# One ring of four PSUM banks for turned probabilities and small products, in a hand-ordered transformer block

## Chip, cores, metric

One core of one Trainium2 chip. The metric is the device time of one execution in microseconds (us), the median of a few runs.

## What is computed

The input is 4 batches of 512 rows of 256 features. A pre-norm attention layer is followed by a pre-norm layer that moves four features of each row; both add to their input.

```python
h = layernorm(x)
q, k, v = h @ Wq + bq, h @ Wk + bk, h @ Wv + bv      # four heads of 64
weights = softmax(q @ k.T / 2)                       # 512x512 for each batch and head
x1 = x + layernorm((weights @ v) @ Wo + bo)
y = layernorm(layernorm(x1)) * gamma + beta
tile = the best of 64 tiles, from the signs of y     # per row; a tile is 4 neighbouring features
mn, mx = least and greatest chosen feature over all 2048 rows, for each tile
u = (chosen features - mn) / (mx - mn)               # clipped, looked up in a spline table of 16 steps
out = x1 + layernorm(layernorm(x1) with the spline's value added to the four chosen features)
```

The extremes of a tile go over all rows, so nothing of the last part can begin before the last row's tile is known.

## The kernel before

The engines run five fixed instruction streams that wait for one another by semaphores. The streams are generated from one list of slots. Work on attention is cut into 64 units: unit g is one head and one block of 128 rows; four units (the heads) make a row block, 16 row blocks the whole. In slot g the kernel emits for unit g: on TensorE the scores (`score_pair`, two units at a time in every second slot, banks `psS`, three), on VectorE the negated row maximum (`row_max`), on ScalarE the exponential with the row sum (`exp`). Four slots later (`TURN`) TensorE turns the 128x512 probabilities by four transposes into a bank of `psT` (two banks) and ScalarE or VectorE copies them to `probsT`: `on_dve` gives VectorE units 1, 2, 7, 9 and 11 of each 16. Six slots later (`WEIGH`) TensorE multiplies them with V into `psV` (`weighted_pair`). Weights and the values that they multiply are split in a high and a low part (`_hi`, `_lo`), so that a projection is three products: hi·lo, lo·hi, hi·hi (`parts`).

All other products are "fills": the turned inputs (`xt0`, `xt1`), the projections (`q0`, `k0`, `q1`, `k1`, `va`, `vb`), and for each group of two row blocks (the last two groups have one) the output projection (`o`), the turned second input (`yt`), the keys of the tiles (`key`), the turned one-hot (`oht`) and the gathered table rows (`ga`). They share two banks `psX` in the order of emission: a fill waits until the fill two before it has been copied out. `PREPS`, `POSTS`, `X_STEPS` and `START` are lists written out by hand that say in which slot each fill and each step on VectorE, ScalarE and GpSimd is emitted; each engine works through its own stream in that order.

At the start, `x_statistics` and `x_scale` find mean and scale of the first 512 rows (statistics by VectorE, the power -1/2 by GpSimd, for all four row blocks at once); `x_norm_of` normalizes; `turn_xn` turns. `low_part` makes the low parts of the weights. TensorE first runs `WARM_UP` = 30 transposes of the identity without use, and `WARM_BETWEEN` = 12 ahead of the first projection.

Per group, `choose` finds the one-hot of the best tile and `far` (a huge number with either sign); `extremes` folds the group's least and negated greatest feature into `acc`, by one `scalar_tensor_tensor` for each row block and side. After the last group `acc` is turned and reduced, and the lookup and the output rows follow on VectorE, ScalarE and GpSimd, with eight stores.

Of the kernel before, what the change touches and what calls it, by code (L numbers as in the profile page):

```python
# [14 lines left out]
P = 128  # L15
# [5 lines left out]
UB = H * T  # L21
# [14 lines left out]
N_LATE = 4  # L36
LAST_FEW = 2
# [4 lines left out]
WARM_UP = 30  # L42
WARM_BETWEEN = 12
# [3 lines left out]
TURN = 4  # L47
WEIGH = 6
NS, NT2, NX = 3, 2, 2
# [7 lines left out]
    {"feats": 2, "feats_low": 3, "o": 5, "stats": 6, "residual": 8, "x1_stats": 10, "yn": 11, "yt": 15, "key": 17,  # L57
     "oht": 18, "ga": 20, "picked": 19, "later": 20, "extremes": 21},
    {"feats": 0, "feats_low": 2, "o": 4, "stats": 6, "residual": 7, "x1_stats": 8, "yn": 9, "yt": 14, "key": 15,
     "oht": 18, "ga": 20, "picked": 18, "later": 23, "extremes": 21},  # L60
    {"feats": 1, "feats_low": 3, "o": 4, "stats": 6, "residual": 8, "x1_stats": 10, "yn": 13, "yt": 15, "key": 16,
     "oht": 17, "ga": 20, "picked": 18, "later": 22, "extremes": 22},
    {"feats": 0, "feats_low": 2, "o": 3, "stats": 5, "residual": 6, "x1_stats": 9, "yn": 11, "yt": 14, "key": 16,
     "oht": 17, "ga": 19, "picked": 18, "later": 21, "extremes": 20},
    {"feats": 1, "feats_low": 2, "o": 3, "stats": 4, "residual": 6, "x1_stats": 7, "yn": 8, "yt": 9, "key": 11,
     "oht": 12, "ga": 13, "picked": 13, "later": 15, "extremes": 18},
    {"feats": 0, "feats_low": 1, "o": 2, "stats": 3, "residual": 6, "x1_stats": 7, "yn": 10, "yt": 12, "key": 14,
     "oht": 16, "ga": 17, "picked": 17, "later": 17, "extremes": 20},
    {"feats": 0, "feats_low": 0, "o": 2, "stats": 3, "residual": 5, "x1_stats": 6, "yn": 7, "yt": 8, "key": 11,
     "oht": 12, "ga": 16, "picked": 14, "later": 17, "extremes": 18},  # L70
    {"feats": 0, "feats_low": 0, "o": 2, "stats": 3, "residual": 5, "x1_stats": 5, "yn": 7, "yt": 7, "key": 8,
     "oht": 9, "ga": 13, "picked": 12, "later": 12, "extremes": 17},
    {"feats": 0, "feats_low": 1, "o": 2, "stats": 3, "residual": 4, "x1_stats": 6, "yn": 7, "yt": 10, "key": 11,
     "oht": 14, "ga": 16, "picked": 15, "later": 15, "extremes": 17},
]
PREPS = [
# [4 lines left out]
]  # L81
X_STEPS = [
    [-17, -15, -13],
    [-15, -14, -13],
    [-21, -19, -18],
    [-22, -22, -18],
]
RECIP = 2
START = {"low_q": -13, "low_k": -13, "low_v": -9, "low_o": 6, "biases": -13, "table": 0, "route_signs": -1,
         "slope_signs": -1, "route": 1, "high_o": 3}  # L90


def base_slot(j):

    n, size = GROUPS[j]
    return (n + size) * H - 1 + WEIGH
# [16 lines left out]
ORDER = {(name, i): at for at, (_, name, i) in enumerate(FILLS)}  # L113


def all_steps():
# [7 lines left out]
    for b in range(NB):  # L124
        first, second, norm = X_STEPS[b]
        steps += [(UB * b + first, "x_stats0", b), (UB * b + second, "x_stats1", b)]
        steps += [(UB * b + norm, "x_norm0", b), (UB * b + norm, "x_norm1", b)]
# [16 lines left out]
def bank_of(name, i):  # L144
    return ORDER[name, i] % NX
# [1077 lines left out]
```

## Time and profile before

| | |
|---|---|
| median of 3 runs | 226.93 us (226.73 to 226.94) |
| the profiled execution's own time | 226.88 us |
| its span, first to last instruction | 225.0 us |
| busy in the span: TensorE, VectorE, ScalarE, GpSimd | 185.1, 175.1, 125.2, 73.1 us |

The time is 1.9 us more than the span. PE is TensorE's matmuls, DVE VectorE, ACT ScalarE, POOL GpSimd, SP the queue that issues most DMAs. Starts are counted from the span's start. A busy TensorE is not TensorE at its peak, since a matmul's shown duration overlaps the next.

### The profile page before, as it was taken

To read this page: it belongs to the slowest core of one execution; us is meant where nothing else is said; L and a number is where in the kernel's file an instruction comes from. 1 tells how busy PE (TensorE), PEld (TensorE's weight loads), DVE (VectorE), ACT (ScalarE), POOL (GpSimd) and SP (SyncE) were. 2 spreads that over 40 slices of the span, in tenths; PEclk is the share of its full clock that TensorE was granted. 3 is DMA by queue.
4 is the path that set the end of the run, shared out by engine and by line. 5 is a ranking of instruction groups with operands and counts; after the bars stand their busy time and mean duration, and the time that the engine had idled before them with its cause. 6 is when DMAs were issued, how large, how long until landed. Compare 5 with 4: busy or idle time off the path is not lost.

```text
span 225.0 us, 4611 instructions
## 1 busy us (share of the span) xinstructions
PE 185.1 (82%) x1585; PEld 145.8 (65%) x1585; DVE 175.1 (78%) x472; ACT 125.2 (56%) x291; POOL 73.1 (32%) x183
## 2 busy tenths in 40 slices
PE   2998769999999999989999999999988888783000
PEld 2976547778787778767767867877667766562000
DVE  2546885578858959985797879799798879977885
ACT  2345352865767676773857675799646863120073
POOL 0220200002002213317132545184376565254180
PEclk9999979999999999999999999999999999799555
DMA  5842000000000000000000000000000000000018
GB/s 153 226 173 93 3 1 0 3 1 0 3 0 3 0 3 0 1 1 4 3 0 0 3 0 0 4 1 3 0 0 3 0 3 3 0 3 0 0 54 319
DMA packets 5175, 6.01 MB, mean 27 GB/s; under 512 B 2081, under 2 KB 3489, under 8 KB 5153
## 3 DMA queue, kind: packets, MB, share of 16 engines
q1 hardware_dynamic: 4464, 5.56, 7.2%
q10 hardware_dynamic: 688, 0.17, 0.4%
q8 instruction: 13, 0.21, 0.4%
q14 instruction: 10, 0.07, 0.1%
HBM read 3.63 MB, written 2.10 MB: 25 GB/s over the span
## 4 chain that ended last, share of the span: by engine, by line
PE 53%; DVE 24%; ACT 7%; issue 5%; POOL 5%; DMA 3%; SPq 1%; DVEq 0%; ACTq 0%; POOLq 0%
PE psV L1125 11%; PE psT L1110 10%; PE psS L1092 8%; PE psX L998 6%; PE psX L1000 5%; PE psX L999 5%; DMA wv<-in_L_attn_Wv 3%; DVE nmax L685 2%; DVE rows_b L954 2%; PE psV L1031 2%; PE psT L1156 2%; ACT probsT L564 2%; DVE G L891 2%; DVE nsl L778 1%; ACT probs L557 1%
## 5 line engine op out<-in xcount | busy, mean ns | idle before, releaser
L557 ACT ACTIVATE probs<-psS,nmax 128x512 f32<-128x512 f32 x64 | 44.3, 692 | 43.9 <-DVE nmax L685 43.8
L685 DVE TENSOR_REDUCE nmax<-psS 128x1 f32<-128x512 f32 x64 | 43.1, 681 | 12.5 <-PE psS L1092 12.2
L1125 PE MATMUL psV<-probsT,V 128*64 128x128 f32 x512 | 35.0, 278 | 3.3 <-ACT probsT L564 1.4
L1110 PE MATMUL psT<-cst,probs 128*128 128x128 f32 x256 | 37.6, 279 | 0.0
L1125 PEld LDWEIGHTS psV<-probsT,V 128*64 128x64 f32 x512 | 27.6, 136 | 14.7 <-issue 9.7
L1110 PEld LDWEIGHTS psT<-cst,probs 128*128 128x128 f32 x256 | 28.7, 142 | 3.4 <-issue 3.1
L564 ACT COPY probsT<-psT 128x512 f32<-128x512 f32 x44 | 25.7, 585 | 6.5 <-PE psT L1110 5.6
L440 POOL COPY rwide<-rrec 128x256 f32<-128x256 f32 x16 | 6.9, 434 | 54.9 <-DVE rrec L696 54.9
L1156 PE MATMUL psT<-cst 128*128 128x128 f32 x103 | 18.1, 332 | 4.3 <-DMA cst<-in_shape_constants 4.3
L1156 PEld LDWEIGHTS psT<-cst 128*128 128x128 f32 x103 | 15.0, 173 | 5.0 <-DMA cst<-in_shape_constants 4.3
L1092 PE MATMUL psS<-k_lo,q_hi 64*128 64x512 f32 x64 | 16.2, 496 | 1.2 <-DVE k_lo L670 0.9
L692 DVE COPY probsT<-psT 128x512 f32<-128x512 f32 x20 | 13.7, 686 | 3.2 <-PE psT L1110 3.1
L615 ACT ACTIVATE rows_b<-x,c 128x256 f32<-128x256 f32 x12 | 6.1, 588 | 14.7 <-DVE c L941 14.7
L430 POOL TENSOR_TENSOR pick<-yn,onehot 128x256 f32<-128x256 f32 x16 | 10.2, 654 | 12.0 <-DVE onehot L768 11.9
L1092 PE MATMUL psS<-k_hi,q_hi 64*128 64x512 f32 x64 | 13.0, 392 | 0.0
L1092 PE MATMUL psS<-k_hi,q_lo 64*128 64x512 f32 x64 | 13.0, 392 | 0.0
L557 ACT ACTIVATION_READ_ACCUMULATOR probs<-psS,nmax 128x1 f32 x64 | 12.6, 197 | 0.0
L534 ACT ACTIVATE signT<-psX,gbT 128x256 bf16<-128x256 f32 (+1 forms) x18 | 8.8, 543 | 4.9 <-PE psX L1047 4.8
L998 PE MATMUL psX<-wo_lo,featsT_hi 128*128 128x256 f32 x32 | 9.7, 304 | 1.5 <-ACT signT L534 0.7
L1092 PEld LDWEIGHTS psS<-k_lo,q_hi 64*128 64x128 f32 x64 | 6.2, 183 | 7.3 <-ACT probs L557 2.3
L670 DVE SCALAR_TENSOR_TENSOR q_lo<-psX,bias_qk,q_hi 128x512 fp32r<-128x512 f32 x8 | 6.0, 746 | 5.5 <-ACT q_hi L500 5.5
L998 PE MATMUL psX<-wv_lo,xnT_hi 128*128 128x256 f32 x32 | 9.6, 301 | 0.0
(168 smaller groups left out, 428.2 us busy)
## 6 DMA issues: line engine op xcount, KB each, us to landing
out_dram<-rows_b SPq DMA_DIRECT2D x8, 256.0 KB, 2.2
x_in<-in_L_attn_x SPq DMA_DIRECT2D x3, 512.0 KB, 3.1
x_in<-in_L_attn_x SPq DMA_DIRECT2D x2, 256.0 KB, 3.6
wq<-in_L_attn_Wq SPq DMA_DIRECT2D x1, 256.0 KB, 5.3
wk<-in_L_attn_Wk SPq DMA_DIRECT2D x1, 256.0 KB, 5.6
wv<-in_L_attn_Wv SPq DMA_DIRECT2D x1, 256.0 KB, 5.8
wo<-in_L_attn_Wo SPq DMA_DIRECT2D x1, 256.0 KB, 5.6
cst<-in_shape_constants ACTq DMA_DIRECT2D x1, 160.0 KB, 3.5
```

The source lines that it names most:

```text
L430: ins = pool.tensor_tensor(pick[:, j % 2, i, :].rearrange("p (n j) -> p n j", j=DS), yn[:, j % 2, i, :].rearrange("p (n j) -> p n j", j=DS ...
L557: act.activation(probs[:, g % NP, :], psS[g % NS][:], ACT.Exp, bias=nmax[:, g % 8:g % 8 + 1], scale=1.0, accum_out=rsum[:, n % 4, h:h + 1] ...
L564: act.copy(probsT[:, g % NP, :], psT[g % NT2][:]).then_inc(turned_act, 1)
L685: dve.tensor_reduce(nmax[:, g % 8:g % 8 + 1], psS[g % NS][:], AX.X, ALU.max, negate=True).then_inc(max_ready, 1)
L692: dve.tensor_copy(probsT[:, g % NP, :], psT[g % NT2][:]).then_inc(turned_dve, 1)
L998: pe.matmul(out, a_hi, b_lo, start=first, stop=False)
L999: pe.matmul(out, a_lo, b_hi, start=False, stop=False)
L1000: return pe.matmul(out, a_hi, b_hi, start=False, stop=last)
L1092: ins = pe.matmul(psS[(g + i) % NS][:], q[rows, b % 2, m, qs], k[rows, b % 2, m, :], start=(k is k_lo), stop=(q is q_hi and k is k_hi))
L1110: ins = pe.transpose(psT[g % NT2][:, k * P:(k + 1) * P], probs[:, g % NP, k * P:(k + 1) * P], ident)
L1125: ins = pe.matmul(psV[DH * i:DH * i + DH, m * P:(m + 1) * P], V[:, b % 2, k, cols], probsT[:, (g + i) % NP, k * P:(k + 1) * P], start=(k = ...
L1156: pe.transpose(psT[0][:, 0:P], ident, ident)
```

## The change

- **Banks.** `psT` and its two banks are gone; `psX` has four (`NR`). Turned probabilities and fills use them in one order of emission (`USES`): each waits until the use four before it has been copied out (`await_bank`).
- **Copies.** `on_dve` is false for all units: ScalarE copies all 64 turned tiles.
- **Slots of a unit.** `UNIT` says per stage which slot of a row block its four units take. Scores and maxima stay; of four units the exponentials come in slots 0, 2, 2, 4, the transposes in 3, 5, 5, 7, the weighted products in 6 and 8. `FIRST_UNIT` holds other ones for the first row block.
- **First rows by halves.** Statistics, scale, normalization and transposes of a batch each work and signal by two row blocks. A projection of q or k does both products with the inputs' high part first, the low part last.
- **Start.** ScalarE's queue loads the identity alone (64 KB); the rest of the constants and both bias vectors go to SP's queue, the biases ahead of Wv. The high part of Wv moves to a slot of its own on ScalarE (`high_v`, ahead of the copies of `xt0`). `WARM_UP` 18, `WARM_BETWEEN` 15. VectorE normalizes ahead of the low parts of the weights.
- **Extremes by additions.** ScalarE makes `far` from the one-hot (0 or 1e38) next to its copy of `oht`; VectorE adds the group's values to it (`cand`) and takes one minimum into `acc`, which holds both row blocks of a group; they are folded once, after the last group of two.
- **Keys.** The tie-breaking product of a group is one matmul, no longer one for each row block.
- **Lists.** `POSTS`, `PREPS`, `X_STEPS` and `START` are new.

```diff
-TURN = 4
-WEIGH = 6
-NS, NT2, NX = 3, 2, 2
+NS, NR = 3, 4
+LAST_PAIR = max(j for j, (_, size) in enumerate(GROUPS) if size == 2)
...
 PREPS = [
-    {"xt0": -12, "xt1": -11, "q0": -10, "k0": -9, "q1": -8, "k1": 0, "va": 1, "vb": 3},
-    {"xt0": -12, "xt1": -12, "q0": -11, "k0": -9, "q1": -9, "k1": -7, "va": -3, "vb": -1},
...
+    {"xt0": -10, "xt1": -8, "q0": -6, "k0": -6, "q1": -5, "k1": 0, "va": -3, "vb": 0},
+    {"xt0": -13, "xt1": -11, "q0": -9, "k0": -7, "q1": -5, "k1": -3, "va": -5, "vb": -3},
...
 X_STEPS = [
-    [-17, -15, -13],
-    [-15, -14, -13],
...
+    [-19, -19, -14, -13],
+    [-18, -15, -14, -14],
...
-START = {"low_q": -13, "low_k": -13, "low_v": -9, "low_o": 6, "biases": -13, "table": 0, "route_signs": -1,
-         "slope_signs": -1, "route": 1, "high_o": 3}
+START = {"low_q": -11, "low_k": -11, "low_v": -7, "low_o": 7, "high_v": -17, "biases": -12, "table": 1,
+         "route_signs": -3, "slope_signs": -1, "route": 9, "high_o": 1}
+UNIT = {"score": (0, 0, 2, 2), "max": (0, 1, 2, 3), "exp": (0, 2, 2, 4),
+        "turn": (3, 5, 5, 7), "weigh": (6, 6, 8, 8)}
+FIRST_UNIT = {"score": (0, 0, 2, 2), "max": (0, 0, 2, 4), "exp": (2, 2, 2, 4),
+              "turn": (3, 4, 7, 7), "weigh": (8, 8, 8, 8)}
+WARM_UP = 18
+WARM_BETWEEN = 15
...
+def all_uses():
+
+    uses = []
+    for s in SLOTS:
+        uses += [("turn", g) for g in units_at("turn", s)] + fills_at(s)
+    return uses
...
 def on_dve(g):
 
-    return g % 16 in (1, 2, 7, 9, 11)
+    return False
...
-            for n, w in (("q", wq), ("k", wk), ("v", wv)):
+            for n, w in (("q", wq), ("k", wk)):
                 sp.dma_start(W[n][:], w.rearrange("(c p) n -> p c n", p=P)).then_inc(w_loaded[n], 16)
+            with nc.allow_non_contiguous_dma(reason="256 biases, one to a partition"):
+                for i, v in enumerate((bq, bk)):
+                    sp.dma_start(bqk[:, i, :], v.rearrange("(c p) -> p c", p=P)).then_inc(bqk_loaded, 16)
+            sp.dma_start(W["v"][:], wv.rearrange("(c p) n -> p c n", p=P)).then_inc(w_loaded["v"], 16)
+            sp.dma_start(cst[:, P:CW], consts[:, P:CW]).then_inc(consts_loaded, 16)
...
+            def not_chosen(j):
+
+                n, size = GROUPS[j]
+                act.wait_ge(onehot_ready, j + 1)
+                if j >= 2:
+                    act.wait_ge(cand_ready, j - 1)
+                act.activation(far[:, j % 2, 0:size, :], onehot[:, n:n + size, :], ACT.Identity, bias=far_off[:, 0:1],
+                               scale=-FAR).then_inc(far_ready, 1)
...
-                for t in range(size):
-                    for e in range(2):
-                        ins = dve.scalar_tensor_tensor(out=acc[:, e, :], in0=far[:, j % 2, t, :],
-                                                       scalar=tmn[:, e, t:t + 1], in1=acc[:, e, :],
-                                                       op0=ALU.max, op1=ALU.min)
...
+                dve.tensor_tensor(cand[:, 0:size, :, :],
+                                  far[:, j % 2, 0:size, :].unsqueeze(2).broadcast_to([P, size, 2, NTILE]),
+                                  tmn[:, 0:size, :].unsqueeze(3).broadcast_to([P, size, 2, NTILE]),
+                                  ALU.add).then_inc(cand_ready, 1)
+                dve.wait_ge(cand_ready, j + 1)
+                ins = dve.tensor_tensor(acc[:, 0:size, :, :], acc[:, 0:size, :, :], cand[:, 0:size, :, :], ALU.min)
...
+            def await_bank(name, i):
+
+                at = ORDER[name, i]
+                if at >= NR:
+                    user, k = USES[at - NR]
+                    if user == "turn":
+                        copied(k)
+                    else:
+                        pe.wait_ge(*copied_out(user, k))
...
                     for c in range(KC):
+                        pe.wait_ge(xnT_hi_ready, 2 * b + c + 1)
+                        pe.matmul(ps[:], W_lo[name][:, c, cols], xnT_hi[:, c, :], start=(c == 0), stop=False)
+                        pe.matmul(ps[:], W_hi[name][:, c, cols], xnT_hi[:, c, :], start=False, stop=False)
+                    for c in range(KC):
                         pe.wait_ge(xnT_ready, 2 * b + c + 1)
-                        ins = parts(ps[:], W_hi[name][:, c, cols], W_lo[name][:, c, cols],
-                                    xnT_hi[:, c, :], xnT_lo[:, c, :], c == 0, c == KC - 1)
+                        ins = pe.matmul(ps[:], W_hi[name][:, c, cols], xnT_lo[:, c, :], start=False,
+                                        stop=(c == KC - 1))
...
+                pe.matmul(ps[:, 0:size * NTILE], ones_b[:], tie_b[:, 0:size, :].rearrange("p t n -> p (t n)"),
+                          start=True, stop=False)
+                for i in range(size):
                     keys = ps[:, i * NTILE:(i + 1) * NTILE]
-                    pe.matmul(keys, ones_b[:], tie_b[:], start=True, stop=False)
...
             for s in SLOTS:
-                if 0 <= s < NU and s % 2 == 0:
-                    score_pair(s)
-                if 0 <= s - WEIGH < NU and s % 2 == 0:
-                    weighted_pair(s - WEIGH)
+                for g in units_at("score", s)[::2]:
+                    score_pair(g)
+                for g in units_at("weigh", s)[::2]:
+                    weighted_pair(g)
...
-                if 0 <= s - TURN < NU:
-                    transposes(s - TURN)
+                for g in units_at("turn", s):
+                    transposes(g)
```

Read from the new lists, TensorE's order at the start becomes: xt0, xt1, 15 idle transposes, q0, k0, q1, va, scores 0 and 1, k1, vb, scores 2 and 3, transposes 0, xt0 of batch 1, scores 4 and 5, transposes 1, xt1, scores 6 and 7, transposes 2 to 4, q0 of batch 1, scores 8 and 9, weighted products 0 to 3. Before it was: xt0, xt1, 12 idle transposes, q0, k0, q1, scores 0 and 1, k1, va, scores 2 and 3, vb, scores 4 and 5, transposes 0, xt0 and xt1 of batch 1, transposes 1, q0 of batch 1, scores 6 and 7, weighted products 0 and 1, transposes 2.

## Rows read from the trace of the kernel before

**Rows 1.** The page: busy time by engine.
```profile
PE 185.1 (82%) x1585; PEld 145.8 (65%) x1585; DVE 175.1 (78%) x472; ACT 125.2 (56%) x291; POOL 73.1 (32%) x183
```
**Rows 2.** Busy time by stretch: stretch, length, PE, PEld, DVE, ACT, POOL, granted clock.
```profile
17.86:36.60 18.74, 14.60 (x94) 10.60 (x93) 12.98 (x34) 8.81 (x21) 1.68 (x3) 0.91 0.04 16
36.60:155.00 118.40, 115.01 (x1036) 90.78 (x1035) 96.19 (x235) 80.11 (x189) 35.64 (x93) 1.00 0.01 2
155.00:182.40 27.40, 24.41 (x243) 19.08 (x241) 24.22 (x67) 18.00 (x44) 13.75 (x42) 1.00 0.00 1
182.40:202.50 20.10, 16.01 (x129) 12.32 (x128) 16.83 (x58) 6.29 (x17) 10.29 (x24) 0.92 0.01 2
...
30.70:34.10 3.40, 2.89 (x10) 2.13 (x9) 2.01 (x5) 1.79 (x5) 0.40 (x1) 0.50 0.01 2
```
**Rows 3.** Timeline of the first 18 us: start, us, engine, line, operation.
```profile
4.29 6.36 PE L1156 MATMUL psT<-cst 128*128 128x128 f32 x30 [4.29 <-DMA cst<-in_shape_constants]
...
6.73 1.04 POOL L376 TENSOR_TENSOR rx<-vt,mhalf 128x4 f32<-128x4 f32 x1
...
8.43 0.63 ACT L573 ACTIVATE wv_hi<-wv 128x512 fp32r<-128x512 f32 x1
...
9.28 1.38 DVE L654 TENSOR_SCALAR xn<-x_in,mvx,rx 128x256 f32<-128x256 f32 x4
...
11.65 1.47 PE L1156 MATMUL psT<-cst 128*128 128x128 f32 x12
...
13.00 0.47 PE L998 MATMUL psX<-xnT_lo,wq_hi 128*128 128x512 f32 x1
...
14.45 0.39 PE L998 MATMUL psX<-xnT_lo,wk_hi 128*128 128x512 f32 x1
...
17.86 0.50 PE L1092 MATMUL psS<-k_lo,q_hi 64*128 64x512 f32 x2
```
**Rows 4.** Timeline behind that, TensorE: scores of unit 2, turned input of batch 1.
```profile
22.71 0.50 PE L1092 MATMUL psS<-k_lo,q_hi 64*128 64x512 f32 x2 [0.88 <-DVE k_lo L670]
...
29.09 0.63 PE L992 MATMUL psX<-cst,xn 128*128 128x128 f32 x4 [2.27 <-DVE xn L654]
```
**Rows 5.** The chain that ended last, in order of time: start, us, what.
```profile
34.73 0.90 PE psS L1092 x6
35.63 1.02 PE psV L1125 x16
36.65 1.02 PE psT L1110 x8
```
**Rows 6.** Groups over the whole span: busy us, mean ns | idle before, releaser.
```profile
L557 ACT ACTIVATE probs<-psS,nmax 128x512 f32<-128x512 f32 x64 | 44.3, 692 | 43.9 <-DVE nmax L685 43.8
...
L564 ACT COPY probsT<-psT 128x512 f32<-128x512 f32 x44 | 25.7, 585 | 6.5 <-PE psT L1110 5.6
...
L692 DVE COPY probsT<-psT 128x512 f32<-128x512 f32 x20 | 13.7, 686 | 3.2 <-PE psT L1110 3.1
...
L793 DVE SCALAR_TENSOR_TENSOR acc<-far,tmn,acc 128x64 f32<-128x64 f32 x32 | 7.8, 286 | 0.6
...
L705 DVE TENSOR_TENSOR featsT<-psV,rspread 128x256 f32<-128x256 f32 x16 | 6.7, 419 | 2.7 <-issue 1.9 <-ACT rspread L508 0.5
...
L383 POOL TENSOR_TENSOR ra<-vt,mhalf 128x2 f32<-128x2 f32 (+1 forms) x9 | 6.4, 710 | 0.8
...
L773 DVE TENSOR_SCALAR far<-onehot 128x128 f32<-128x128 bf16 (+1 forms) x9 | 2.0, 222 | 0.3
```
**Rows 7.** Waits between 36.6 and 155 us: us in total, times, longest.
```profile
ACT probs L557 <- DVE nmax L685: 31.4, 29, 3.0
...
PE psV L1125 <- ACT probsT L564: 1.4, 4, 0.4
```
**Rows 8.** Timeline of one `key` product, TensorE.
```profile
160.66 0.20 PE L1056 MATMUL psX<-tie_b,ones_b 2*128 2x64 bf16 x1
...
160.96 0.20 PE L1056 MATMUL psX<-tie_b,ones_b 2*128 2x64 bf16 x1
```

More of the change, by code:

```diff
@@ L56 @@
 POSTS = [
[L57 to L74, printed above, removed]
+    {"feats": 0, "feats_low": 3, "o": 8, "stats": 10, "residual": 11, "x1_stats": 11, "yn": 13, "yt": 19,
+     "key": 20, "oht": 22, "ga": 26, "picked": 24, "later": 24, "extremes": 27},
@@ new lines @@
+    {"feats": 0, "feats_low": 3, "o": 3, "stats": 4, "residual": 6, "x1_stats": 7, "yn": 8, "yt": 13, "key": 15,
+     "oht": 16, "ga": 19, "picked": 17, "later": 21, "extremes": 21},
+    {"feats": 1, "feats_low": 3, "o": 3, "stats": 4, "residual": 7, "x1_stats": 9, "yn": 10, "yt": 14, "key": 15,
+     "oht": 16, "ga": 19, "picked": 17, "later": 17, "extremes": 20},
+    {"feats": 0, "feats_low": 0, "o": 1, "stats": 4, "residual": 6, "x1_stats": 10, "yn": 12, "yt": 14,
+     "key": 16, "oht": 17, "ga": 20, "picked": 17, "later": 23, "extremes": 21},
@@ new lines @@
+    {"feats": 1, "feats_low": 2, "o": 4, "stats": 6, "residual": 7, "x1_stats": 7, "yn": 8, "yt": 9, "key": 11,
+     "oht": 13, "ga": 16, "picked": 13, "later": 16, "extremes": 18},
+    {"feats": 0, "feats_low": 1, "o": 1, "stats": 2, "residual": 6, "x1_stats": 8, "yn": 10, "yt": 12, "key": 14,
+     "oht": 16, "ga": 21, "picked": 20, "later": 22, "extremes": 27},
+    {"feats": 0, "feats_low": 1, "o": 2, "stats": 4, "residual": 5, "x1_stats": 7, "yn": 10, "yt": 10, "key": 13,
+     "oht": 18, "ga": 19, "picked": 18, "later": 23, "extremes": 25},
@@ new lines, with slot_of, slots_of, units_at @@
+FIRST_UNIT = {"score": (0, 0, 2, 2), "max": (0, 0, 2, 4), "exp": (2, 2, 2, 4),
+              "turn": (3, 4, 7, 7), "weigh": (8, 8, 8, 8)}
+WARM_UP = 18
+WARM_BETWEEN = 15
+def slot_of(stage, g):
+    return g - g % H + (FIRST_UNIT if g < H else UNIT)[stage][g % H]
+def slots_of(stage):
+    at = {}
+    for g in range(NU):
+        at.setdefault(slot_of(stage, g), []).append(g)
+    return at
+UNITS = {stage: slots_of(stage) for stage in UNIT}
+def units_at(stage, s):
+    return UNITS[stage].get(s, [])
@@ L141, in steps_at @@
     return [(name, i) for at, name, i in STEPS if at == s]
+def all_uses():
[3 more added lines that the diff above has]
+    return uses
+USES = all_uses()
+ORDER = {use: at for at, use in enumerate(USES)}
 def bank_of(name, i):
-    return ORDER[name, i] % NX
+    return ORDER[name, i] % NR
 def filled_count(name, i):
-    return ORDER[name, i] // NX + 1
+    at = ORDER[name, i]
+    return sum(k % NR == at % NR and USES[k][0] != "turn" for k in range(at + 1))
 def spread_slot(n):
-    return H * n + H - 1 + (WEIGH - 1 if n < NT - 1 else TURN)
+    return H * n + H - 1 + (SPREAD if n < NT - 1 else LAST_SPREAD)
 def on_dve(g):
-    return g % 16 in (1, 2, 7, 9, 11)
+    return False
 def sandwich(nc, x, wq, bq, wk, bk, wv, bv, wo, bo, gamma, beta, bases, slopes, oscale, consts, out):
@@ L597, in _ @@
                         recip_spread(n)
-                if 0 <= s < NU:
-                    exp(s)
-                if 0 <= s - TURN < NU and not on_dve(s - TURN):
-                    copy_turned(s - TURN)
+                for g in units_at("exp", s):
+                    exp(g)
+                for g in units_at("turn", s):
+                    if not on_dve(g):
+                        copy_turned(g)
                 for name, i in steps_at(s):
@@ L843, in _ @@
                         copy_out[name](i)
-                if 0 <= s - TURN < NU and on_dve(s - TURN):
-                    copy_turned(s - TURN)
+                for g in units_at("turn", s):
+                    if on_dve(g):
+                        copy_turned(g)
                 for name, i in steps_at(s):
```

143 lines of the change are left out of this document (76 added, 67 removed), and 4 rows, old and new, of the table PREPS.

## Prediction

> **What bounds the kernel now.** I read the page first: TensorE is busy for 82% of the span and VectorE for 78% [rows 1]. Such shares mix stages, so next I cut the span where its character changes [rows 2].
>
> Between 36.6 and 155 us TensorE is idle for 118.40 - 115.01 = 3.4 us. This stretch is bound by TensorE's work; VectorE has 19% to spare and ScalarE 32%. From 155 to 182.4 VectorE is busy for 24.22 of 27.40 us, about as long as TensorE, which waits for 3.0. From 182.4 to 202.5 there is a dependent tail with VectorE busy for 16.83 of 20.10. Behind 202.5 comes the lookup, 225.0 - 202.5 = 22.5 us, in which nothing is changed but the bank it reads. The start is the loose part: from 17.86 to 36.6 TensorE is idle for 18.74 - 14.60 = 4.1 us, and 30.7 to 34.1, right behind most of that idleness, ran at granted clock 0.50, the lower of the two levels.
>
> The timeline of the start shows why [rows 3]. GpSimd has the scale of the first rows at 6.73 + 1.04 = 7.77, but VectorE normalizes only at 9.28, because two low parts of weights stand ahead in its stream. The rows are ready at 9.28 + 1.38 = 10.66; the first projection starts at 13.00, the first scores at 17.86. Later TensorE stops for 2.27 us, up to 29.09, until VectorE has normalized batch 1 [rows 4]. The first weighted product comes at 35.63 [rows 5].
>
> **The change, part by part. The start.** The second half of the statistics ends when it did before; GpSimd's power over two columns takes 0.71 [rows 6] where four took 1.04, so the second half's scale is there at 6.73 + 0.71 = 7.44. VectorE no longer has the low parts ahead, and half a normalization is 1.38 / 2 = 0.69: the rows are ready at 8.1 instead of 10.66. The idle transposes end at 4.29 + 18 x 0.212 = 8.1 as well. The 0.212 is 6.36 / 30, the rate of the first ones; later, 12 took 1.47, 0.12 each, so the first ran at the lower clock [rows 3]. The eight useful transposes take 1.7 at that rate, to 9.8. Of the 15 idle ones four are slow, to 10.7, when the first 30 had ended before; eleven at 0.12 end at 12.0. ScalarE's copies of the turned input lie beside them, behind the high part of Wv, which started at 8.43. Two bias issues now stand ahead of Wv's load in SP's queue; at some 0.5 each, Wv is there by 9.4, its high part by 10.0, the two copies by 11.2. If the load is later than that, q0 is later by as much. The other loads behind it in that queue come later too, by up to three issues; their users stand many slots on. q0 starts at 12.0 instead of 13.00, as only its last two products need the input's low part. Gain 1.0.
>
> Then the order pays. A projection takes 14.45 - 13.00 = 1.45. With four banks q0, k0, q1 and va need not wait for one another's copies: 5.8 us, and the first scores start at 17.8. Scores take 0.90 [rows 5]; with k1 and vb those of unit 2 start at 21.6, against 22.71 before with vb still to do. From there to the first weighted product it was 35.63 - 22.71 = 12.9 us. Take off vb, 1.45; add the scores of units 8 and 9, 0.90, and three transposes of units, 3 x 0.51: 13.9. TensorE was idle in it for 4.1 - 0.88 = 3.3; the halves bring batch 1's rows sooner, but I still count stops of 2.5 (behind k1's low part, batch 1's rows and an exponential). And the lower clock, which cost half of 3.4 us, should not return: 13.9 - 0.8 - 1.7 = 11.4, so the first weighted product at 33.0 with 2.4 us more work done: 2.6 + 2.4 = 5.0 ahead. **I take 4.5**, as the lower clock may return for a part. Bounds: 1.0 from q0 alone; 1.0 + 4.1 + 1.7 = 6.8 when all idleness goes.
>
> **The middle.** A key of two row blocks saves a tie product: 0.30 from one to the next with two others between [rows 8], some 0.2 of it the tie; seven groups give 1.5. Twenty copies leave VectorE (13.7 us) and cost ScalarE 20 x 0.585 = 11.7 [rows 6]; in this stretch ScalarE goes from 80.1 to about 90 of 118 us. Their cover is its idle time: it waits for VectorE's maxima alone for 31.4 us here [rows 7]. If the cover is gone, 16 copies cost 16 x 0.585 = 9.4. TensorE now waits 1.4 us for ScalarE's copies [rows 7]; with half as many copies again, 1 us more. Behind a late copy stand the transposes that need its bank, then all fills, since one ring serves both in strict order; before, a late fill held up fills alone until its bank came round. ScalarE's stream now has two exponentials together and then two copies, at least 2 x 0.69 + 2 x 0.585 = 2.6 us, and a pair of units lasts (182.4 - 35.6) / 31 = 4.7 on average. **Net 0.5.** Bounds: 3.4 + 1.5 = 4.9 gained, 9.4 lost.
>
> The Trainium skill's page "ScalarE: Activation LUTs", in its rules for kernel authors, puts elementwise work on VectorE and not on ScalarE. Here the rows say the opposite of a copy out of PSUM, 0.585 on ScalarE and 0.686 on VectorE [rows 6]. By the rule the move would be a loss in itself, on the side of the slower rival below; by the rows it takes 2.0 us off the two engines' sum.
>
> **From 155 us to the last extremes.** VectorE loses three more copies at some 0.6 (1.8) and five `far` at 0.22 (1.1); ScalarE makes `far` while TensorE turns the one-hot, and if that doesn't hide it, it delays each by as much. A pair's extremes were four operations of 0.286, with overlap 1.0; now two of 256 elements, by the nearest row (128x256, 0.419 [rows 6]) 0.84, and one fold more, about 0.3: nothing in all. VectorE has 12% idle here, so most of the 2.9 is felt. Against it: in the new list the extremes of group 6 stand ahead of the last one-hot in VectorE's stream, some 1.3 us in the last group's chain. **I take 1.5.** Bounds: 0 and 2.9.
>
> Sum against the profiled execution's 226.88 us: 226.88 - 4.5 - 0.5 - 1.5 = 220.4. That execution stands 0.05 under the median, which I leave out.
>
> **Rivals.** *The lead is partly given back (0.20).* TensorE gets ahead, but the chain from scores over maximum and exponential to copy sets the pace in pairs without fills, where TensorE has 0.90 + 1.02 + 1.02 = 2.9 us of work [rows 5] and ScalarE at least 2.6. For it: ScalarE's waits for maxima [rows 7]. Against: 3.4 us idle in 118. Price, if the idle time of the middle doubles: 220.4 + 3.4 = 223.8.
>
> *Copies become the limit (0.10), slower.* With ScalarE alone copying and one ring in strict order, each moved copy is exposed. Place: 36.6 to 155, TensorE's waits for `probsT` and for banks. Price: 9.4 in place of the 1 that I count, 228.8. It decides from 6.5 us of further waits on, 0.2 a pair. Against: ScalarE's 32% idle.
>
> *The middle tightens too (0.14).* With VectorE relieved, maxima come sooner; half of the 3.4 and most of the 3.0 idle between 155 and 182.4 go: 220.4 - 1.7 - 2.5 = 216.2.
>
> *The start does not move (0.06).* Ahead of q0 stand 18 + 8 + 15 = 41 transposes for 30 + 8 + 12 = 50, with a possible gap before the rows are ready, so TensorE may stay at the lower clock for longer. If the gain of the start is lost: 224.9.
>
> The page "TensorE: Matmul & The Clock Gate", Part 4, says that transposes do not count as activity for the clock. The trace disagrees: before its faster idle transposes the engine had done nothing but transposes [rows 3]. By the page their number would not matter; by the rows it may.
>
> *Forecast (0.50).*
>
> **How the numbers follow.** A measurement of this kernel can tell 0.2%, 0.45 us, from no change. Slower is the second rival, 0.10; same gets 0.03 from the edges of the first and the last; the rest, 0.87, is faster. The forecast's own range, start and tail between their bounds, is 218 to 223. The whole range goes down past the third rival, to 215.5, and up to the last, to 224.9; outside are the slower rival and the far ends, under 2 in 10.
>
> **What the profile after would show.** First projection near 12.0, scores of unit 2 near 21.6, first weighted product near 33.0 with scores 8 and 9 done, no lower clock between 10.7 and the tail. From there to the last weighted product TensorE idle for 4 to 6 us and waiting under 3 us for `probsT`. The last extremes near 196, then 22.5 us. I am wrong if TensorE waits over 6 us for copies, if the lower clock shows behind 12 us, or if the last one-hot stands long behind group 6's extremes.

## The result, and the profile after

The changed kernel takes 214.89 us (median of 4; 213.36 to 215.64) against 226.83 (4) of the kernel before on the same chip: a ratio of 0.947, 95% interval 0.941 to 0.953. Measured again beside the experiments it took 213.63 us (6) against 226.82 (17): 0.945, 0.941 to 0.948. So it is faster by 12 to 13 us; the prediction said 6.5 and gave 215.5 as the low end. Its executions differ by 1%, and the granted clock goes with it: a span of 211.5 us had a mean of 0.960, one of 213.8 us 0.939.

The profiled execution took 213.36 us, its span is 211.5. Its busy time by engine on the page, beside [rows 1]:

```profile
PE 177.3 (84%) x1571; PEld 141.0 (67%) x1571; DVE 159.3 (75%) x430; ACT 135.9 (64%) x320; POOL 76.5 (36%) x192
```

To see where the 13.5 us of span went, cut both executions at the same events: start of the first projection, of the first and of the last weighted product, end of the last extremes. Below, "the middle" runs from the first to the last weighted product and "the tail" from there to the last extremes. Busy time by stretch (columns as in [rows 2]; the granted clock is the share of TensorE's full speed, 1.00 or 0.50 in the rows, or a mean of the two), the kernel before first:

```profile
0.00:13.00 13.00, 8.64 (x51) 8.32 (x51) 5.66 (x17) 4.44 (x8) 2.83 (x12) 1.00 0.67 198
13.00:35.63 22.63, 18.20 (x98) 12.99 (x98) 14.58 (x36) 9.97 (x22) 1.95 (x4) 0.92 0.13 47
35.63:182.38 146.75, 140.37 (x1289) 110.64 (x1289) 121.34 (x302) 98.33 (x232) 49.37 (x134) 1.00 0.01 2
182.38:202.43 20.05, 16.02 (x128) 12.33 (x127) 16.85 (x58) 6.29 (x17) 10.25 (x23) 0.91 0.01 2
```

and the changed kernel, with the lookup as last row:

```profile
0.00:10.22 10.22, 6.07 (x41) 5.83 (x42) 5.93 (x17) 4.44 (x8) 2.29 (x11) 1.00 0.70 201
10.22:31.53 21.31, 18.82 (x116) 13.98 (x114) 15.23 (x34) 12.78 (x29) 3.89 (x9) 1.00 0.23 75
31.53:168.11 136.58, 134.63 (x1261) 107.61 (x1259) 104.15 (x262) 105.00 (x251) 50.73 (x136) 1.00 0.01 2
168.11:189.22 21.11, 16.00 (x134) 12.10 (x134) 17.32 (x58) 7.55 (x21) 10.99 (x25) 1.00 0.01 3
189.22:211.50 22.28, 1.83 (x26) 1.51 (x26) 16.70 (x62) 6.11 (x12) 8.59 (x12) 0.62 0.24 94
```

| stretch | before | after | forecast |
|---|---|---|---|
| to the first projection | 13.0 | 10.2 | 12.0 |
| to the first weighted product | 22.6 | 21.3 | 21.0 |
| to the last extremes (middle and tail) | 166.8 | 157.7 | 163.0 |
| to the end | 22.6 | 22.3 | 22.5 |

Two rows failed, the first by 1.8 us and the third by 5.3. In the middle TensorE's idle time fell from 146.75 - 140.37 = 6.4 us to 136.58 - 134.63 = 1.95, and VectorE's busy share from 83% to 76%, while ScalarE's rose from 67% to 77%.

The timeline of the start, beside [rows 3]:

```profile
4.09 3.58 PE L1230 MATMUL psS<-cst 128*128 128x128 f32 x18 [4.09 <-DMA cst<-in_shape_constants]
...
7.16 0.73 DVE L711 TENSOR_SCALAR xn<-x_in,mvx,rx 128x256 f32<-128x256 f32 x2 [0.29 <-POOL rx L423]
...
7.51 1.32 PE L1061 MATMUL psX<-cst,xn 128*128 128x128 f32 x8
...
8.66 1.80 PE L1230 MATMUL psS<-cst 128*128 128x128 f32 x15
...
10.22 0.48 PE L1079 MATMUL psX<-xnT_hi,wq_lo 128*128 128x512 f32 x1
...
15.92 0.50 PE L1167 MATMUL psS<-k_lo,q_hi 64*128 64x512 f32 x2
...
20.61 0.50 PE L1167 MATMUL psS<-k_lo,q_hi 64*128 64x512 f32 x2 [0.71 <-ACT probs L617]
```

The rows are ready at 7.16 + 0.73 = 7.89 (forecast 8.1). But the eight useful transposes took 1.32 in place of 1.7, and all 15 idle ones ran at 1.80 / 15 = 0.12 us: the faster rate, which the forecast put at 10.7, was there before the useful transposes began.

The waits of 36.6 to 155 us, beside [rows 7] (engine and line <- releaser: us in total, times, longest):

```profile
ACT probs L617 <- DVE nmax L743: 11.0, 16, 1.7
```

31.4 us became 11.0. No row of TensorE waiting for `probsT` is left in this stretch. The groups of the copy and of the new extremes over the whole span, beside [rows 6]:

```profile
L624 ACT COPY probsT<-psX 128x512 f32<-128x512 f32 x64 | 34.5, 593 | 6.1 <-PE psX L1184 5.4
...
L594 ACT ACTIVATE far<-onehot,far_off 128x128 f32<-128x128 bf16 (+1 forms) x9 | 3.5, 390 | 2.4 <-DVE cand L847 1.4 <-DVE onehot L826 1.0
```

The 20 added copies cost ScalarE what the forecast took (0.593 each, against 0.585). A pair's extremes cost the 0.42 for each of two operations that it took; with the shapes kept apart:

```profile
L847 DVE TENSOR_TENSOR cand<-far,tmn 128x256 f32<-128x256 f32 x7 | 3.0, 425 | 0.2
```

### The profile page after: what moved, and what is told of

Same layout as the page of the kernel before. It is cut to its first block, busy times and chain, and to the rows that moved or that the text cites. A ratio compares the mean times of both kernels' runs of the same rounds, so it can differ in the third digit from the quotient of the medians.

```text
span 211.5 us, 4606 instructions
## 1 busy us (share of the span) xinstructions
PE 177.3 (84%) x1571; PEld 141.0 (67%) x1571; DVE 159.3 (75%) x430; ACT 135.9 (64%) x320; POOL 76.5 (36%) x192
## 4 chain that ended last, share of the span: by engine, by line
PE 60%; DVE 23%; issue 5%; POOL 4%; ACT 4%; DMA 1%; DVEq 0%; ACTq 0%; POOLq 0%
PE psV L1199 11%; PE psS L1167 11%; PE psX L1184 10%; PE psX L1079 4%; PE psX L1080 3%; PE psX L1083 3%; PE psX L1067 3%; PE psX L1068 3%; PE psX L1069 3%; DVE nmax L743 3%; DVE rows_b L1014 2%; DVE G L951 2%; PE psV L1104 2%; PE psX L1120 2%; DMA x_in<-in_L_attn_x 1%
## 5 line engine op out<-in xcount | busy, mean ns | idle before, releaser
L624 ACT COPY probsT<-psX 128x512 f32<-128x512 f32 x64 | 34.5, 593 | 6.1 <-PE psX L1184 5.4
L1199 PEld LDWEIGHTS psV<-probsT,V 128*64 128x64 f32 x512 | 27.4, 136 | 11.5 <-issue 6.1
L1184 PE MATMUL psX<-cst,probs 128*128 128x128 f32 x256 | 34.3, 276 | 0.0
L1184 PEld LDWEIGHTS psX<-cst,probs 128*128 128x128 f32 x256 | 28.1, 140 | 3.0 <-issue 2.1
L1230 PE MATMUL psS<-cst 128*128 128x128 f32 x96 | 14.9, 299 | 4.1 <-DMA cst<-in_shape_constants 4.1
L477 POOL TENSOR_TENSOR pick<-yn,onehot 128x256 f32<-128x256 f32 x16 | 10.2, 655 | 16.9 <-DVE onehot L826 16.9
L1230 PEld LDWEIGHTS psS<-cst 128*128 128x128 f32 x96 | 11.8, 154 | 4.8 <-DMA cst<-in_shape_constants 4.1
L617 ACT ACTIVATION_READ_ACCUMULATOR probs<-psS,nmax 128x1 f32 x64 | 13.3, 208 | 0.0
L422 POOL TENSOR_SCALAR vt<-mvx 128x2 f32<-128x2 f32 x8 | 1.8, 224 | 28.9 <-DVE mvx L687 28.9
L550 ACT ACTIVATE k_hi<-psX,bias_qk 128x512 fp32r<-128x512 f32 x8 | 5.5, 688 | 6.7 <-PE psX L1083 6.7
L833 DVE TENSOR_REDUCE nsl<-pick 128x8 f32<-128x512 f32 (+1 forms) x9 | 8.8, 981 | 1.1 <-POOL pick L477 1.1
```

What stands on the lines that cost most here:

```text
L477: ins = pool.tensor_tensor(pick[:, j % 2, i, :].rearrange("p (n j) -> p n j", j=DS), yn[:, j % 2, i, :].rearrange("p (n j) -> p n j", j=DS ...
L617: act.activation(probs[:, g % NP, :], psS[g % NS][:], ACT.Exp, bias=nmax[:, g % 8:g % 8 + 1], scale=1.0, accum_out=rsum[:, n % 4, h:h + 1] ...
L624: act.copy(probsT[:, g % NP, :], psX[bank_of("turn", g)][:]).then_inc(turned_act, 1)
L833: dve.tensor_reduce(nsl[:, n:n + size, :], pick[:, j % 2, 0:size, :].rearrange("p t (n j) -> p t j n", j=DS), AX.X, ALU.add).then_inc(nsl_ ...
L1184: ins = pe.transpose(psX[bank_of("turn", g)][:, k * P:(k + 1) * P], probs[:, g % NP, k * P:(k + 1) * P], ident)
L1199: ins = pe.matmul(psV[DH * i:DH * i + DH, m * P:(m + 1) * P], V[:, b % 2, k, cols], probsT[:, (g + i) % NP, k * P:(k + 1) * P], start=(k = ...
```

## The experiments

Times are medians beside runs of the kernel before (226.7 to 227.0 throughout); "+6.4" is against 213.63 of the changed kernel or against 226.8 of the kernel before, as the section says. The edits are given in short form. The medians of the kernel before agree within 0.3 us, but the two of the changed kernel, 214.89 and 213.63, lie 1.3 apart, and most executions of the kernel before lie between 224.8 and 227.4. So a difference under some 1.5 us counts only where the profile shows its place; the 0.45 us that the prediction took as what can be told from no change came from three executions.

### One part taken out of the changed kernel

The first kernel is the changed one itself; the others put back one part:

```diff
 # e1_copies_back
-    return False
+    return g % 16 in (1, 2, 7, 9, 11)
 # e2_two_rings: turns on banks 0 and 1, fills on 2 and 3, each waiting for the second before
+    return i % 2 if name == "turn" else 2 + ORDER[name, i] % 2
 # e3_old_slots
-"exp": (0, 2, 2, 4), "turn": (3, 5, 5, 7)
+"exp": (0, 1, 2, 3), "turn": (4, 5, 6, 7)
```

> The changed kernel itself, to compare the others with. Expected 213.4 to 215.6 us, median 214.9. The pair of profiles shows where the surplus came from: up to the first projection 2.8 us, from there to the first weighted product 1.3, from there to the last weighted product 10.2 (of it 4.4 idle time of TensorE), tail 1.0 lost, lookup 0.2 gained. The question for the runs beside this one: which edit took away the idle time of the middle.

> The changed kernel with units 1, 2, 7, 9 and 11 of each 16 copied by VectorE again. Theory 'relief' (the middle tightened because VectorE lost 13.7 us of copies): idle time of TensorE between first and last weighted product goes from 1.9 back toward 6.4 us, time 214.9 + 3 to 4.5 = 218 to 219.4. Theory 'order' (the slots of a unit and the lists did it) and theory 'ring' (four shared banks did it): within 1 us of 214.9.

> The changed kernel with the four banks split again, two for turned probabilities and two for fills; streams and lists unchanged. Theory 'ring': TensorE's waits for copies come back, 214.9 + 2 to 4 = 217 to 219, part of it in the start, where q0, k0, q1 and va follow one another. Theories 'relief' and 'order': only the start loses, at most 1.5 us, 215 to 216.4.

> The changed kernel with the slots of a unit as before from the second row block on: exponentials in slots 0, 1, 2, 3 and transposes in 4, 5, 6, 7. Theory 'order': exponentials in pairs and early transposes keep TensorE fed, so that without them 2 to 4 us come back, 217 to 219. Theories 'relief' and 'ring': within 1 us of 214.9.

Measured: 213.63; copies back 219.99 (+6.4, ratio to before 0.972, 0.968 to 0.976); two rings 219.99 (+6.4; 0.973, 0.969 to 0.977); old slots 225.08 (+11.4; 0.995, 0.992 to 0.998). Each rival failed, and each theory held in direction with a size beyond its range: three removals cost 24 us of a change that brought 13. In the profiles, the copies given back make the middle 143.2 us long in place of 136.6, with 5.4 us more of TensorE's idle time and 3.4 us at half clock: TensorE now waits for VectorE's copies (the row below) and 2.0 us for its features, while ScalarE's waits for maxima stay near what they were, 11.9 us against 11.0. With two rings the stretch from the first projection to the first weighted product is 23.1 us in place of 21.3, and the middle 140.2.

```profile
PE psV L1199 <- DVE probsT L750: 3.5, 3, 1.7
```

The lists were written for all three together; a part that is taken out leaves them misfitted. So removals tell that a part is needed, not what it is worth.

What they do tell is the place. With the old slots TensorE's waits for copies are the largest of all its waits behind the first load (waits over the whole span):

```profile
PE psV L1199 <- ACT probsT L624: 10.1, 11, 2.4
```

One of them in the same kernel's timeline, ScalarE's rows first:

```profile
162.94 0.69 ACT L617 ACTIVATE probs<-psS,nmax 128x512 f32<-128x512 f32 x1 [1.03 <-DVE nmax L743]
...
163.62 0.58 ACT L624 COPY probsT<-psX 128x512 f32<-128x512 f32 x1
...
160.90 0.66 PE L1184 MATMUL psX<-cst,probs 128*128 128x128 f32 x4
...
162.05 0.40 PE L1167 MATMUL psS<-k_hi,q_hi 64*128 64x512 f32 x2
164.34 0.88 PE L1199 MATMUL psV<-probsT,V 128*64 128x128 f32 x12 [1.89 <-ACT probsT L624]
```

The turned tile stands in its bank from 160.90 + 0.66 = 161.56 on. ScalarE is idle for 1.03 us up to 162.94, but not with the copy: the exponential of the next unit stands ahead of it and waits for its maximum. Copy and weighted product follow 2 us late. In the new slots no exponential stands in the odd slots where the copies for the next weighted pair are.

### Parts added to the kernel before

```diff
 # g1_copies: on_dve false for all units, nothing else
 # g3_slots: exp (0, 2, 2, 4), turn (3, 5, 5, 7), VectorE keeps its 20 copies
 # g5_copies_slots: both
 # g4_three: both, and one ring of four banks; old lists, start, keys and extremes
```

> The kernel before with the copies alone moved: ScalarE copies all 64 turned tiles, in the old slots, with the old rings and lists. Theory 'pairing' (the new slots of a unit are what makes the moved copies free; without them a weighted product waits for the last copy, 0.5 to 2 us in many pairs, as the run with old slots showed): slower than before, 226.8 + 2 to 6 = 229 to 233. Theory 'relief' (a VectorE with 13.7 us less work is a gain by itself): 222 to 225.5.

> The kernel before with the slots of a unit alone changed: exponentials in slots 0, 2, 2, 4 and transposes in 3, 5, 5, 7; VectorE keeps its 20 copies, the rings and lists are the old ones. Theory 'pairing': by themselves the slots bring little, 225 to 227.5, since the copies were waited for only 1.4 us before. Theory 'order' (earlier transposes are a gain of their own, as their loss of 11.4 us in the changed kernel would say): 218 to 223.

> The kernel before with both: all copies on ScalarE and the new slots of a unit, old rings and lists. Theory 'pairing': the two together are better than either, 222 to 225.5, waits for probsT under 2 us. Theory 'lists' (the structure brings little until the lists are fitted to it): 225 to 229.

> The kernel before with all copies on ScalarE, the new slots of a unit and one ring of four banks, old lists, old start, old extremes and keys. Theory 'structure': these three carry the gain of the middle, about 5 us, 220 to 223. Theory 'lists': the old lists were fitted to the old rings, so that a ring in strict order stalls with them, 225 to 231; the gain then needs the new lists.

Against 226.8 before:

| | us | ratio (95%) | first and last weighted product | ScalarE's waits for maxima, 36.6 to 155 |
|---|---|---|---|---|
| copies alone | 229.61 | 1.014 (1.009 to 1.019) | 36.7, 186.9 | 23.5 |
| slots alone | 223.43 | 0.988 (0.984 to 0.992) | 35.5, 179.7 | 14.8 |
| copies and slots | 222.30 | 0.983 (0.979 to 0.987) | 35.5, 178.1 | 13.3 |
| copies, slots, ring | 220.08 | 0.974 (0.970 to 0.978) | 33.7, 175.9 | 14.0 |

"Relief" falls: copies alone cost 2.8 us. "Pairing" holds for the pair, since the slots turn that loss into a gain of 4.5, but not for the slots by themselves: they bring 3.4 without the copies, nearer to "order", and 7.3 with them. It is the slots that more than halve ScalarE's waits for maxima (31.4 us before [rows 7]), with VectorE's copies still in place. "Structure" holds for the three parts together. With copies and slots alone the middle is 4.2 us shorter than the 146.75 of the kernel before:

```profile
35.54:178.11 142.57, 138.77 (x1286) 110.08 (x1285) 109.55 (x282) 106.92 (x252) 49.76 (x133) 1.00 0.01 2
```

The ring adds 2.2 in the medians. In the profiles nearly all of it lies between the first projection and the first weighted product; copies and slots, then with the ring:

```profile
12.98:35.54 22.56, 18.41 (x100) 13.91 (x99) 14.07 (x35) 10.67 (x23) 1.76 (x4) 0.92 0.15 48
```

```profile
13.03:33.66 20.63, 16.58 (x101) 12.50 (x99) 13.97 (x35) 10.37 (x23) 1.83 (x4) 1.00 0.16 52
```

TensorE is idle there for 4.1 us in both. What differs is its busy time, 1.8 us, and the granted clock: 3.4 us at half clock without the ring, none with it. So these two profiles don't show that the ring itself is worth the 2.2; its place in the changed kernel is what the run with two rings shows. TensorE's waits for `probsT` in the kernel with the copies alone:

```profile
PE psV L1125 <- ACT probsT L564: 5.4, 11, 1.2
```

With copies and slots there is no such row. These three parts, with the old lists, give half of the gain.

### Which slots

```diff
 # the kernel before, all copies on ScalarE, and
 # m1_exps: exp (0, 2, 2, 4), turn (4, 5, 6, 7)
 # m2_turns: exp (0, 1, 2, 3), turn (3, 5, 5, 7)
```

> The kernel before with all copies on ScalarE and the exponentials in slots 0, 2, 2, 4, the transposes in their old slots 4, 5, 6, 7. Copies alone gave 229.6, with both new rows of slots 222.3. Theory 'odd slots free' (in the old slots an exponential, which waits for its maximum, stands in ScalarE's stream ahead of the copy that the next weighted product needs; with the exponentials in even slots nothing stands ahead of it): most of the gain is here, 222.3 to 224.5, TensorE's waits for probsT under 2 us. Theory 'earlier turns' (what helps is that units 0 and 2 are turned a slot earlier): 227.5 to 229.6, waits near 5 us.

> The kernel before with all copies on ScalarE and the transposes in slots 3, 5, 5, 7, the exponentials in their old slots 0, 1, 2, 3. Theory 'odd slots free': 226.5 to 229.6, TensorE's waits for probsT 3 us or more. Theory 'earlier turns': 222.3 to 224.5, waits under 2 us.

Neither 229.61, exponentials alone 223.79, transposes alone 225.48, both 222.30. TensorE's waits for `probsT`, exponentials moved, then transposes moved:

```profile
PE psV L1132 <- ACT probsT L569: 0.7, 2, 0.4
```

```profile
PE psV L1132 <- ACT probsT L569: 3.8, 7, 1.2
```

"Odd slots free" is the larger half: it takes the waits from 5.4 to 0.7. The earlier transposes help by themselves more than it allowed (4.1 where it had 0 to 3), so that both count, and they overlap.

### Lists and loads

```diff
 # n1_old_lists: POSTS, PREPS, X_STEPS, START as before ("high_v": -17 kept)
 # n3_old_first: START, PREPS[0], X_STEPS[0] as before
 # n4_old_rest: POSTS, PREPS[1:], X_STEPS[1:] as before
 # n2_old_loads: constants in one load and both biases on ScalarE's queue, Wv right behind Wk
```

> The changed kernel with the old lists of fills and steps (Wv's high part ahead of the copies of the first turned rows, as in the change). Theory 'structure' (copies, slots, ring, halves and loads carry the gain; the lists only fit it): 215.5 to 218. Theory 'lists' (the order written out by hand is worth as much as the structure): 219 to 222, near the 220.1 that copies, slots and ring gave with the old lists and the old start.

> The changed kernel with the loads as before: all constants in one load on ScalarE's queue, the two bias vectors on that queue behind them, Wv directly behind Wk. The changed kernel measured 213.6. Theory 'loads' (weights landed 3.7 to 4.0 us after issue in place of 5.3 to 5.8, since 160 KB of constants stood no longer beside them, and the first projection was early by that): first projection 1 to 1.5 us later, 214.6 to 215.2. Rival (idle transposes and the input's rows set the first projection, the weights are hidden): 213.2 to 214.1.

> The changed kernel with the old lists for the first batch and the start alone (START, and the first rows of PREPS and X_STEPS); groups and later batches keep the new ones. All lists old gave 219.7, all new 213.6, so 6.1 us are to be divided. Theory 'the lists earn it in the start' (order of the first fills, low parts of the weights behind the normalization, no stretch at the lower clock): 217.5 to 219.5, first projection 11.2 to 11.6, the lower clock back behind 25 us. Rival (groups and later batches carry it): 214 to 216.

> The changed kernel with the old lists for the groups and for the later batches (POSTS, and all rows of PREPS and X_STEPS but the first); the start keeps the new ones. Theory 'the lists earn it in the start': 214 to 216, first weighted product near 31.6. Rival (groups and later batches carry it): 217 to 219.5, TensorE idle for over 4 us between first and last weighted product.

Against 213.63: all lists old 219.73 (+6.1), those of the start 215.34 (+1.7), all others 219.76 (+6.1), old loads 213.96 (+0.3). "Lists" holds and "structure" falls; "the lists earn it in the start" falls too, and its rival holds (the 219.76 stands 0.3 above its range). Of the 1.7 for the start's lists, 1.1 shows as a later first weighted product (32.8 against 31.7 us); the tail of that profile is another 1.0 longer, with 6.9 us at half clock where the changed kernel has none, so that only the 1.1 is laid to the lists.

With n1_old_lists the parts can be added up one behind the other: copies +2.8, slots -7.3, ring -2.2, all else but the lists -0.4 (219.73 against 220.08), the lists -6.1. In this order the lists are worth more than copies and slots together.

Where they earn it, the stretches of n4_old_rest tell, from the first projection to the first and to the last weighted product:

```profile
10.54:38.02 27.48, 23.20 (x128) 17.14 (x125) 15.94 (x35) 14.03 (x31) 3.85 (x9) 0.94 0.18 58
38.02:175.20 137.18, 132.54 (x1254) 105.73 (x1253) 106.30 (x266) 104.44 (x249) 51.04 (x136) 1.00 0.01 2
```

Both together are 6.8 us longer than in the changed kernel. TensorE's idle time is 4.6 us in the middle, against 1.95, and 4.3 ahead of it, against 2.5: 4.5 of the 6.8. The idle time ahead and most of the remainder belong to batch 1's first projection, which the old lists put right behind batch 1's turned rows. The timeline of TensorE there, in n4_old_rest:

```profile
23.45 0.50 PE L1158 MATMUL psS<-k_lo,q_hi 64*128 64x512 f32 x2 [0.97 <-ACT probs L608]
...
25.55 0.88 PE L1052 MATMUL psX<-cst,xn 128*128 128x128 f32 x6 [0.34 <-DVE xn L702]
28.69 0.70 PE L1070 MATMUL psX<-xnT_hi,wq_lo 128*128 128x512 f32 x1 [2.26 <-ACT xnT_hi L534]
29.19 0.63 PE L1071 MATMUL psX<-xnT_hi,wq_hi 128*128 128x512 f32 x1
```

and the busy time of two stretches, the stop and what followed:

```profile
26.20:28.69 2.49, 0.23 (x3) 0.03 (x1) 1.14 (x3) 2.49 (x7) 0.00 (x0) 1.00 0.00 0
28.69:32.10 3.41, 3.41 (x10) 2.27 (x12) 1.33 (x3) 0.88 (x2) 0.40 (x1) 0.51 0.01 2
```

Behind 2.3 us of idleness TensorE worked for 3.4 us at a granted clock of 0.51, which by half of that time cost another 1.7. The new list has the scores of two units and three units' transposes between batch 1's turned rows and that projection, and neither the stop nor the lower clock comes. The old loads made the first projection 0.7 us later (11.1 in place of 10.4) and the time 0.3, within the spread: they are hardly felt, and their rival holds.

### Small parts, and the tail

```diff
 # e4_old_warm
-WARM_UP = 18, WARM_BETWEEN = 15
+WARM_UP = 30, WARM_BETWEEN = 12
 # e5_old_keys: a tie product for each row block
 # e6_old_extremes: far by VectorE behind the one-hot, four scalar_tensor_tensor for a pair
 # t1_tail
-POSTS[5] "picked": 20, "extremes": 27; POSTS[7] "residual": 4, "picked": 21
-POSTS[8] "yn": 14, "yt": 14, "key": 18, "oht": 20, "ga": 22
+POSTS[5] "picked": 16, "extremes": 22; POSTS[7] "residual": 5, "picked": 16
+POSTS[8] "yn": 9, "yt": 10, "key": 13, "oht": 16, "ga": 18
```

> The changed kernel with the old numbers of idle transposes, 30 at the start and 12 ahead of the first projection, in place of 18 and 15. The changed kernel itself measured 213.6 beside the other runs. Theory 'start' (idle transposes stood on the path: rows and weights are there earlier than TensorE): nine more of 0.109 to 0.213 us, first projection at 11.7 to 12.5 in place of 10.2 to 10.4, 215 to 216. Rival (the start is bound by the rows or by Wv, or by maxima behind it): within 0.5 of 213.6.

> The changed kernel with a tie-breaking product for each row block again, as before. The prediction counted 0.2 us for each of seven: 213.6 + 1.4 = 215.0. Rival (the trace shows 0.08 us between a tie's start and what it adds, 12 against 6 ties giving 0.84 us): 214 to 214.5. Rival (hidden): 213.6.

> The changed kernel with the extremes as before: VectorE makes far behind each one-hot and folds by four operations. Theory 'VectorE bounds the tail': far is 0.2 us for each of four late groups and a pair's fold 0.1 to 0.2 longer, the fold of the two halves 0.3 shorter: 213.6 + 0.7 to 1.5 = 214.3 to 215.1. Rival (far on ScalarE stands ahead of the copy of the turned one-hot and waits for the extremes of two groups before, which cost the tail its 1.0 us): 212.6 to 213.6.

> The changed kernel with another order in the tail alone: the sum over group 5's picked features moves into the idle 1.0 us ahead of group 7's residual, group 5's extremes ahead of group 7's one-hot, the last group's normalization ahead of the rest, its turned input, keys, one-hot and gather earlier. Theory 'VectorE's idle time in the tail is an order that can be mended': 213.6 - 1.0 to 1.5 = 212.1 to 212.6, above the noise of this kernel only just. Rival (GpSimd's powers or TensorE's chain bound it): 213.2 to 214.

In e6_old_extremes group 7's `far` overwrites group 5's before it is used, so the extremes come out different; the operations are as many as before.

Old idle transposes 215.26 (+1.6), first projection at 11.5 in place of 10.4, and every later stretch as long as in the changed kernel: "start" holds, with 1.1 of the 1.6 shown in the profile. Old keys 215.31 (+1.7): from first to last weighted product 137.45 us against 136.58, so 0.9 is the keys, the 0.84 of the first rival; its profile has 6.8 us at half clock in the tail, which is 1.5 us longer than the changed kernel's, and the rest is put down to that. Old extremes 214.10 (+0.5): no more than the spread, so that neither theory is told from the other, and the edit is worth little. The reordered tail 214.84: no gain. VectorE's idle 1.0 us was halved, but new idle time came up behind it, waiting for GpSimd's power (0.7) and for the last keys (1.2 in place of 0.7). TensorE's idle time in the tail stayed (5.0 us against 5.1); the tail came out 1.1 longer because 3.4 us of it ran at half clock. So the reordering removed no wait in sum, as its rival said, and the time, 0.8 above the rival's range, is in part the clock's.

## Why the prediction was wrong, step by step

**The failed step is "Net 0.5" for the middle.** It counted the moved copies as a cost of about 1 us and saw in the new slots only "two exponentials together and then two copies", one more load on ScalarE. The slots have no term of their own in the sum, and with the lists they were the largest one. Without the 1.5 for keys the term says a loss of 1.0 for copies, slots and ring, and with all of the next term's 1.5 a gain of 0.5; with copies and slots alone the stretch between first and last weighted product became 4.2 us shorter. Copies alone do cost (2.8 in all, where the slower rival took 9.4 and the term about 1), and the slots give 7.3 on top. The sum treated ScalarE's idle 31.4 us [rows 7] as cover for copies. It was no cover: in a fixed stream an engine that waits for a maximum can't do the copy behind it. The same row, read as "what stands behind this wait", named the mechanism.

**The bound of the middle left out the idle time behind it.** Its 3.4 us [rows 2] came from 36.6 to 155; the 3.0 from 155 to 182.4 stood in the next term, which took 1.5. From first to last weighted product it was 6.4 in all, and 4.4 of it went. With 2.4 of work moved ahead and 0.9 for keys that is 7.7 of the 10.2 measured. Some 0.9 more is no gain but a shift: an output projection of six matmuls, which ended right at the last weighted product in the kernel before, stands behind it in the changed one, from 169.13 to 170.04. The kernel before, then the changed one:

```profile
182.17 0.28 PE L1000 MATMUL psX<-wo_hi,featsT_hi 128*128 128x256 f32 x1
182.38 1.09 PE L1125 MATMUL psV<-probsT,V 128*64 128x128 f32 x16
```

```profile
168.11 1.09 PE L1199 MATMUL psV<-probsT,V 128*64 128x128 f32 x16 [0.39 <-ACT probsT L624]
169.13 0.39 PE L1067 MATMUL psX<-wo_lo,featsT_hi 128*128 128x256 f32 x1
```

The last 1.6 us, a shorter busy time of TensorE, no run here settles (a busy TensorE may contain waits that overlap its modelled ends).

**The start: right in its larger part.** First to first, 21.3 us against 21.0 forecast; from the scores of unit 2, at 20.61, to the first weighted product 10.9 against 11.4. The first projection came at 10.2 and 10.4 in the two profiles where the forecast had 12.0, because it carried the end of the first 30 transposes (10.7) over from the kernel before as the time of the faster rate. That rate came between 7 and 8 us here, so that the transposes behind it took half. In the first profile 14 transposes were slow where the forecast had 30; 16 at 0.104 less each are the 1.7 us of that term. e4_old_warm shows idle transposes on the path; whether fewer than 33 would do wasn't tried. That the lower clock would not return held: 1.00 from 10.22 to 189.2 us.

**Keys** were put at 1.5 (seven times 0.2 is 1.4) and are 0.9. **The lists** were read for order but not priced; 6.1 us hang on them, about half ahead of the first weighted product. Of the stops there, [rows 4] among them, 1.2 us of waits for `xn` are left.

**The tail** is 1.1 longer, 21.11 against 20.05, where the term from 155 us on had 1.5 less (in it, three copies at 0.6 each, though [rows 6] has 0.686). The output projection that moved behind the last weighted product is 0.9 of the 1.1; the kernel before, besides, spent 3.4 us of its tail at half clock (0.91 in its row) and the changed one none. The extremes of group 6 do stand ahead of the last one-hot, as forecast, and ScalarE's `far` adds a wait that it missed: for group 7 it stands ahead of the copy of the one-hot and waits until group 5's extremes have left the buffer. TensorE waits 0.4 us for that copy, and e6_old_extremes, without this wait, is not faster. ScalarE's timeline:

```profile
181.81 0.35 ACT L594 ACTIVATE far<-onehot,far_off 128x64 f32<-128x64 bf16 x1 [1.45 <-DVE cand L847]
182.06 0.24 ACT L601 COPY onehotT<-psX 64x128 bf16<-64x128 bf16 x1
```

**The rule weighed in the prediction** is a row in the Trainium skill's page "ScalarE: Activation LUTs", rules for kernel authors, which puts `relu`, `max`, `min`, `add` and `mul` on VectorE. It doesn't name a copy; the prediction carried it over to one. The loss of 2.8 us in g1_copies looks like it but has another reason. The copies still took 0.587 us there, less than VectorE's 0.686 [rows 6]; the loss was their place in the stream, and with other slots the move is a gain. For `far`, a multiplication with an addition, the rows go the page's way: 0.390 on ScalarE, 0.222 on VectorE [rows 6].

**The rivals.** Nearest came "the middle tightens too", 216.2, with a chance of 0.14. But its cause, a relieved VectorE, is not what the runs show: copies alone took ScalarE's waits for maxima from 31.4 to 23.5 us and made the kernel slower; slots alone took them to 14.8 and made it faster. That the number lies near is luck. What a relieved VectorE is worth shows in e1_copies_back, and by another way than maxima: TensorE waits there for VectorE's copies themselves. The other rivals all put the time above the forecast. Of the signs of being wrong, neither long waits for copies nor the lower clock behind 12 us came.

## What to carry to other kernels

Idle time of an engine with a fixed instruction stream is cover only for work that stands ahead of the wait; before pricing a moved operation, name the waiting instruction it will stand behind, and price a change of slots as a term of its own. Where an order written by hand is fitted to several edits, test them by adding to the old kernel as well as by removing from the new one: removals, the lists' among them, summed to 30 us of a change that brought 13. Carry over a duration, not the time at which a rate changed in another execution.

## What the runs showed of the hardware

The faster rate of the first transposes came at different times: from one transposition to the next 213 ns turned to 109 ns at 10.1 us in the kernel before, and in the changed kernel at 6.9 us in one profile and 8.0 in the next, with nothing but transposes ahead of it each time. The column of the granted clock reads 1.00 for these first microseconds, so the lower rate is read from the spacing alone. A stop of about 2.3 us near 26 to 29 us was followed by some 3.4 us at half clock in the kernel before and in n4_old_rest, one of 2.49 us by as much in g5_copies_slots; g4_three has a stop of 2.49 us in the same place and no such stretch, so the stop alone does not decide it.
